# Head-wise fp8 masks, own masks for the last head's second kind, converting loads and a shorter last order in a graph attention kernel

**Profile.** How to read it: one execution, slowest core, us unless ns; L and a number is a source line. 1 busy time by engine, 2 the same in 40 slices (tenths; PEclk the granted TensorE clock), 3 DMA queues, 4 the chain that set the end, 5 groups by cost and what they waited for, 6 DMA issues and landing times.

```text
span 254.0 us, 11557 instructions; the slowest of 8 cores (251.1 to 254.0 us)
## 1 busy us (share of the span) xinstructions
PE 226.9 (89%) x5335; PEld 220.2 (87%) x5335; DVE 230.9 (91%) x328; ACT 213.5 (84%) x197; POOL 18.3 (7%) x32
## 2 busy tenths in 40 slices
PE   1799885899999999999999999999999999649960
PEld 1648775899999999999999999999999999539960
DVE  2579999999999999999999999999999999953785
ACT  2079999998999999999999999999999999941120
POOL 1000007900000000000000000000000000020121
PEclk9999997999999999999999999999999999956996
DMA  5984778355565555566556555666666665000011
GB/s 89 292 301 108 224 176 233 107 172 179 182 188 192 172 174 170 170 174 184 183 179 185 179 176 168 172 173 178 180 191 184 183 172 170 4 0 3 5 45 41
DMA packets 13265, 39.75 MB, mean 156 GB/s; under 512 B 1568, under 2 KB 4000, under 8 KB 13216
## 3 DMA queue, kind: packets, MB, share of 16 engines
q1 hardware_dynamic: 12928, 39.00, 51.7%
q10 hardware_dynamic: 288, 0.00, 0.1%
HBM read 38.47 MB, written 0.52 MB: 154 GB/s over the span
## 4 chain that ended last, share of the span: by engine, by line
ACT 71%; PE 13%; issue 7%; DVE 4%; DMA 3%; SPq 0%; POOLq 0%; ACTq 0%; DVEq 0%; POOL 0%
ACT masks L410 65%; PE ps L361 5%; ACT feat L417 4%; PE ps L341 3%; DMA adj_f<-in_xT 3%; PE ps L365 2%; PE ps L329 2%; ACT hs L423 2%; DVE val L513 1%; ACT L445 1%; DVE masks L509 0%; ACT hs L457 0%; DVE masks L485 0%; POOLq L72 0%; ACTq L406 0%
## 5 line engine op out<-in xcount | busy, mean ns | idle before, releaser
L361 PE MATMUL ps<-feat,masks 128*128 128x66 f16 x4096 | 196.9, 195 | 9.2 <-DVE masks L509 5.7
L361 PEld LDWEIGHTS ps<-feat,masks 128*128 128x128 fp8e4 x4096 | 182.2, 99 | 10.2 <-DVE masks L509 6.5
L410 ACT ACTIVATE masks<-d_rows,s_all 128x1024 fp8e4<-128x1024 f32 x133 | 177.7, 1485 | 0.1
L365 PE MATMUL ps<-feat,adj_f 128*128 128x132 f16 x1024 | 146.5, 225 | 0.7 <-issue 0.7
L485 DVE TENSOR_SCALAR masks<-d_rows,s_all 128x1024 fp8e4<-128x1024 f32 x123 | 97.4, 841 | 0.8 <-ACT d_rows L431 0.8
L509 DVE TENSOR_TENSOR masks<-masks,adj_f 128x1024 f32<-128x1024 f32 x64 | 77.1, 1207 | 1.2 <-issue 1.2
L365 PEld LDWEIGHTS ps<-feat,adj_f 128*128 128x128 fp8e4 x1024 | 67.1, 98 | 0.8 <-issue 0.8
L329 PE MATMUL ps<-w_ext,adj_f 128*128 128x136 f32 x128 | 18.2, 303 | 3.4 <-DMA adj_f<-in_xT 1.9
L329 PEld LDWEIGHTS ps<-w_ext,adj_f 128*128 128x128 f32 x128 | 17.0, 208 | 4.2 <-DMA adj_f<-in_xT 2.2
L520 DVE TENSOR_TENSOR feat<-val,feat 128x1024 f16<-128x1024 f32 x16 | 19.5, 1224 | 0.0
L513 DVE TENSOR_TENSOR val<-hs,wgt_n 128x1024 f32<-128x1024 f32 x16 | 19.5, 1222 | 0.0
(11 more groups left out here) (59 smaller groups left out, 46.1 us busy)
## 6 DMA issues: line engine op xcount, KB each, us to landing
adj_f<-in_adj SPq DMA_DIRECT2D x64, 512.0 KB, 3.9
adj_f<-in_xT SPq DMA_DIRECT2D x8, 512.0 KB, 10.7
xb<-in_x_own SPq DMA_DIRECT2D x1, 512.0 KB, 6.7
out_rows<-hs SPq DMA_DIRECT2D x4, 128.0 KB, 1.8
w_nat<-in_w_nat SPq DMA_DIRECT2D x1, 64.0 KB, 2.6
w_ext<-in_w_t SPq DMA_DIRECT2D x1, 64.0 KB, 2.8
bias_rows<-in_bias SPq DMA_DIRECT2D x1, 64.0 KB, 7.7
att<-in_att_src ACTq DMA_DIRECT2D x1, 0.5 KB, 2.8
```

Of the source, the lines that this page charges most:

```text
L361: pe.matmul(ps[:, t, h * HALF:(h + 1) * HALF], m_f8[:, slot, nodes, h], feat[:, jt, h, level * HALF:(level + 1) * HALF], start=jt == 0 and ...
L365: mm = pe.matmul(ps[:, t, ALONE:SUMS], a_f8[:, slot, nodes, 3], by_level[:, jt, level, 1, :, :], start=False, stop=jt == NT - 1 and level ...
L410: op = act.activation(m_f8[:, i % RING, :, h], d_rows[:, h, :], ACT.Sigmoid, bias=s_all[:, i, h:h + 1], saturate=False)
```

**Starting point.**

| | before |
|---|---|
| time, median of 3 runs | 256.81 us (256.71 to 257.12) |
| the profiled execution's own time | 255.74 us |
| its span, slowest core (4) | 254.0 us |
| spans of the 8 cores | 251.1 to 254.0 us |
| mean granted TensorE clock, core 4 | 0.965 |
| busy: TensorE matmul | 226.9 us (89%) |
| busy: VectorE | 230.9 us (91%) |
| busy: ScalarE | 213.5 us (84%) |
| busy: GpSimd | 18.3 us (7%) |
| chain that ended last, by engine | ScalarE 71%, TensorE 13%, VectorE 4%, DMA 3% |

**Computes.**

```
def _L0_gnn_ref(x, adj_matrix, weight, att_src, att_dst, bias):
    n = x.shape[0]
    heads = att_src.shape[1]
    f_out = weight.shape[0] // heads
    h_prime = (x @ weight.T).reshape(n, heads, f_out)
    alpha_src = jnp.sum(h_prime * att_src, axis=-1)
    alpha_dst = jnp.sum(h_prime * att_dst, axis=-1)
    C = alpha_src[None, :, :] + alpha_dst[:, None, :]
    adj_t = adj_matrix.T[..., None]
    tau = adj_t * jnp.exp(jnp.maximum(0.2 * C, C))
    tau_sum = jnp.sum(tau, axis=1, keepdims=True)
    att_weights = tau / tau_sum
    z = jnp.einsum('mnh,nhf->mhf', adj_t * att_weights, h_prime)
    return z.reshape(n, heads * f_out) + bias
x = _layernorm(x + _L0_gnn_ref(x, adj, ...), axis=-1)
```

**Modification.**

- The masks have a plane of fp8 bytes for each head. ScalarE and VectorE write packed bytes, and TensorE reads packed weights.
- The adjacency is loaded by GpSimd's DMA queue, which converts float32 to fp8 on the way, instead of by SyncE's; its ring lies in the first quarter of the x buffer.
- Masks and adjacency are combined by bitwise AND of int32 words. For the last head a further instruction makes (not mask) AND adjacency, which lies in the next quarter of the x buffer.
- The last head's first kind takes its mask and its second kind takes these masks of its own, each against both levels in one matmul. The second kind over all edges is summed for three heads only.
- LAST_BY_TILE goes from 6 to 2, and ScalarE's share of the comparisons behind tile 8 from 17 to 21 of 32.
- At the end VectorE reads PSUM itself, and ScalarE normalises all but the last two destination tiles.

```diff
-ADJ8 = 1.875
...
-LAST_BY_TILE = 6
+LAST_BY_TILE = 2
...
-ACT_HEADS = (2, 2, 2, 2, 3, 2, 2, 2)
+ACT_HEADS = (2, 3, 2, 3, 3, 2, 3, 3)
...
-    ALONE = HEADS * HALF
-    SUMS = ALONE + HEADS * V
+
+    MERGED, LAST = HEADS - 1, HEADS - 1
+    SHARED = MERGED * V
+    FIRST_KIND = SHARED + HALF
+    SECOND_KIND = FIRST_KIND + SHARED
+    SUMS = SECOND_KIND + FIRST_KIND
...
-        adj_f = sb("adj_f", [P, RING, ND])
-        masks = sb("masks", [P, RING, ND])
+
+
+        x_cols = sb("x_cols", [P, NCH, ND])
+        masks = sb("masks", [P, RING, HEADS, ND], F8)
...
-        q_own = sb("q_own", [P, DT, HEADS])
+        q_own = sb("q_own", [P, DT, HEADS + 1])
...
-        x_cols = adj_f
-        x16 = adj_f[:, :, :].bitcast(BF16).rearrange("p c (n k) -> p c n k", k=2)[:, :, :, 1]
+        minus_mean = sb("minus_mean", [P, DT])
+        shift = sb("shift", [P, DT])
+
+        a_f8 = x_cols[:, :, :].bitcast(F8).rearrange("p c (j n) -> p (c j) n", n=ND)
+        a_words = a_f8.bitcast(I32)
+        m_words = masks[:, :, :, :].bitcast(I32)
...
-        sums = hs_flat[:, 0:DT * SUMS].rearrange("p (t v) -> p t v", t=DT)
-        by_head = sums[:, :, 0:ALONE].rearrange("p t (h q v) -> p t h q v", h=HEADS, q=2)
-        tail = sums[:, :, ALONE:SUMS].rearrange("p t (h v) -> p t h v", h=HEADS)
-        y = hs_flat[:, DT * SUMS:DT * (SUMS + HF)].rearrange("p (t k) -> p t k", t=DT)
-        main = hs_flat[:, DT * (SUMS + HF):DT * (SUMS + HF + HEADS * V)].rearrange("p (t h v) -> p t h v", t=DT, h=HEADS)
-        m_f8 = masks[:, :, :].bitcast(F8).rearrange("p r (n h) -> p r n h", h=4)
-        a_f8 = adj_f[:, :, :].bitcast(F8).rearrange("p r (n h) -> p r n h", h=4)
+        first_kind = ps[:, :, 0:FIRST_KIND].rearrange("p t (h v) -> p t h v", h=HEADS + 1)
+        wanted = ps[:, :, FIRST_KIND:SECOND_KIND]
+        second_kind = ps[:, :, SECOND_KIND:SUMS]
+        both_kinds = ps[:, :, 0:2 * FIRST_KIND].rearrange("p t (q c) -> p t q c", q=2)
+        y = hs_flat[:, 0:DT * HF].rearrange("p (t k) -> p t k", t=DT)
+        main_rows = hs_flat[:, DT * HF:DT * (HF + FIRST_KIND)].rearrange("p (t k) -> p t k", t=DT)
+        main = main_rows.rearrange("p t (h v) -> p t h v", h=HEADS + 1)
...
-            for r in range(NR):
-                slot = r * ROUND % RING
-                if r < RING // ROUND:
-
-                    sp.wait_ge(proj_psum, (r + 1) * ROUND)
-                    sp.wait_ge(x_maxed, (r + 1) * ROUND)
-                    sp.wait_ge(rough_psum, (r + 1) * ROUND)
-                    if r == 0:
-                        sp.wait_ge(d_psum, HEADS * NH)
+
+            sp.wait_ge(x_in[NCH - 1], 16)
+            sp.dma_start(xb[:, :, :], x_own.rearrange("(t p) k -> p t k", p=P)).then_inc(own_in, 16)
+            sp.dma_start(bias_rows[:, :], bias.rearrange("(a n) -> a n", a=1).to_broadcast([P, HF])).then_inc(own_in, 16)
+
+            for k in range(NPART):
+                if k < NPART - 1:
+                    sp.wait_ge(norm_by_scalar, k + 1)
                 else:
-                    sp.wait_ge(tile_used, (r + 1) * ROUND - RING)
-                sp.dma_start(adj_f[:, slot:slot + ROUND, :],
-                             adj[r * ROUND * P:(r + 1) * ROUND * P, :].rearrange("(j p) n -> p j n", p=P)
-                             ).then_inc(adj_in[slot // ROUND], 16)
-                if r == RING // ROUND - 1:
-                    sp.dma_start(xb[:, :, :], x_own.rearrange("(t p) k -> p t k", p=P)).then_inc(own_in, 16)
-                    sp.dma_start(bias_rows[:, :], bias.rearrange("(a n) -> a n", a=1).to_broadcast([P, HF])).then_inc(own_in, 16)
-            for k in range(NPART):
-                sp.wait_ge(norm_done, k + 1)
+                    sp.wait_ge(norm_by_vector, 1)
                 sp.dma_start(out[k * PART * P:(k + 1) * PART * P, :].rearrange("(t p) k -> p t k", p=P),
...
+            def load_edges(r):
+
+                slot = r * ROUND % RING
+                if r < RING // ROUND:
+
+                    c = slot // (RING // 2)
+                    gp.wait_ge(proj_psum, c + 1)
+                    gp.wait_ge(x_maxed, c + 1)
+                    gp.wait_ge(rough_psum, c + 1)
+                    if r == 0:
+                        gp.wait_ge(d_psum, HEADS * NH)
+                else:
+                    gp.wait_ge(tile_used, (r + 1) * ROUND - RING)
+                gp.dma_start(a_f8[:, slot:slot + ROUND, :],
+                             adj[r * ROUND * P:(r + 1) * ROUND * P, :].rearrange("(j p) n -> p j n", p=P)
+                             ).then_inc(adj_in[slot // ROUND], 16)
+
+            for r in range(RING // ROUND):
+                load_edges(r)
...
+            for r in range(RING // ROUND, NR):
+                load_edges(r)
...
                 gp.tensor_scalar(var_eps[:, part(k)], mean_var[:, part(k), 1], EPS, 1.0, ALU.add, ALU.mult).then_inc(rstd_step, 1)
                 gp.wait_ge(rstd_step, 2 * k + 1)
                 gp.tensor_tensor(rstd[:, part(k)], var_eps[:, part(k)], minus_half[:, part(k)], ALU.pow).then_inc(rstd_step, 1)
+                if k < NPART - 1:
+                    gp.wait_ge(rstd_step, 2 * k + 2)
+                    gp.tensor_tensor(shift[:, part(k)], minus_mean[:, part(k)], rstd[:, part(k)], ALU.mult).then_inc(shift_ready, 1)
...
             def products(jt, t):
                 slot, nodes = jt % RING, slice(t * P, (t + 1) * P)
-                for h in range(HEADS):
+                for h in range(MERGED):
                     for level in range(2):
-                        pe.matmul(ps[:, t, h * HALF:(h + 1) * HALF], m_f8[:, slot, nodes, h],
-                                  feat[:, jt, h, level * HALF:(level + 1) * HALF],
+                        pe.matmul(both_kinds[:, t, :, h * V:(h + 1) * V], masks[:, slot, h, nodes],
+                                  feat[:, jt, h, level * HALF:(level + 1) * HALF].rearrange("p (k v) -> p k v", k=2),
                                   start=jt == 0 and h == 0 and level == 0, stop=False, skip_group_check=True)
+                for kind in range(2):
+                    place = kind * SECOND_KIND + SHARED
+                    pe.matmul(ps[:, t, place:place + HALF], masks[:, slot, LAST, nodes] if kind == 0 else a_f8[:, RING + slot, nodes], by_level[:, jt, :, kind, LAST, :],
+                              start=False, stop=False, skip_group_check=True)
                 for level in range(2):
-                    mm = pe.matmul(ps[:, t, ALONE:SUMS], a_f8[:, slot, nodes, 3], by_level[:, jt, level, 1, :, :],
+                    mm = pe.matmul(ps[:, t, SECOND_KIND:SECOND_KIND + SHARED], a_f8[:, slot, nodes],
+                                   by_level[:, jt, level, 1, 0:MERGED, :],
                                    start=False, stop=jt == NT - 1 and level == 1, skip_group_check=True)
...
-                    op = act.activation(m_f8[:, i % RING, :, h], d_rows[:, h, :], ACT.Sigmoid,
+                    op = act.activation(masks[:, i % RING, h, :], d_rows[:, h, :], ACT.Sigmoid,
...
-                act.wait_ge(sums_done, (k + 1) * PART)
-                act.activation(sums[:, part(k), :], ps[:, part(k), 0:SUMS], ACT.Copy).then_inc(sums_out, 1)
+
+            for k in range(NPART - 1):
+                act.wait_ge(shift_ready, k + 1)
+                for t in range(part(k).start, part(k).stop):
+                    op = act.activation(y[:, t, :], y[:, t, :], ACT.Identity, bias=shift[:, t:t + 1], scale=rstd[:, t:t + 1])
+                op.then_inc(norm_by_scalar, 1)
...
-                return dve.tensor_scalar(m_f8[:, i % RING, :, h], d_rows[:, h, :],
+                return dve.tensor_scalar(masks[:, i % RING, h, :], d_rows[:, h, :],
...
-                dve.tensor_tensor(masks[:, slots, :], masks[:, slots, :], adj_f[:, slots, :], ALU.min).then_inc(masks_ready, 1)
+                if r == 0:
+
+                    dve.wait_ge(proj_psum, 4)
+                    dve.wait_ge(rough_psum, 4)
+                dve.scalar_tensor_tensor(out=a_words[:, slice(RING + slots.start, RING + slots.stop), :], in0=m_words[:, slots, LAST, :], scalar=-1,
+                                         in1=a_words[:, slots, :], op0=ALU.bitwise_xor, op1=ALU.bitwise_and).then_inc(left_out, 1)
+                edges = a_words[:, slots, :].rearrange("p j (a w) -> p j a w", a=1).to_broadcast([P, ROUND, MERGED, ND // 4])
+                dve.tensor_tensor(m_words[:, slots, 0:MERGED, :], m_words[:, slots, 0:MERGED, :], edges, ALU.bitwise_and)
+                dve.wait_ge(left_out, r + 1)
+                dve.tensor_tensor(m_words[:, slots, LAST, :], m_words[:, slots, LAST, :], a_words[:, slots, :],
+                                  ALU.bitwise_and).then_inc(masks_ready, 1)
...
-                dve.wait_ge(sums_out, k + 1)
+                dve.wait_ge(sums_done, tiles.stop)
                 if k == 0:
                     dve.wait_ge(q_ready, 1)
-                for t in range(tiles.start, tiles.stop):
```

(68 more changed lines are left out.)

**Outcome.** Run time went up by 2.0%.

The changed kernel takes 261.75 us (median of 4 runs, 260.76 to 262.45), the kernel before beside it 256.76 us. The ratio is 1.0197, with a 95% interval of 1.0149 to 1.0245: 2% slower. Medians are over all executions; a ratio leaves out slow ones, in which one die ran at a lower clock or which took over 1.5% longer than the fastest. The profiled execution took 262.45 us, its slowest core (5) has a span of 260.0 us, and the cores spread much wider than before: 252.5 to 260.0 us instead of 251.1 to 254.0. Cores 2 and 3 had a mean granted clock of 0.84 in all four executions; core 5 had 0.945 in the profiled one.

A forecast was written before the change was run, and what follows sets the result against it. TensorE, VectorE and ScalarE were taken to bound the kernel together, so none gains alone; 4 to 5 us from the masks and about 8 from the tail gave 245.0 us, range 238.0 to 256.0.

The forecast's parts named there:

- The step on VectorE: Mask making on VectorE: 28 fewer comparisons save 22 us, packed bytes perhaps 10, keeping the edges costs 27 more.
- TensorE's step: Main-loop matmuls: 726 columns per destination tile instead of 792, a source tile in about 2.8 us, 12 us over 64 tiles.
- ScalarE's step: Comparisons on ScalarE: 161 instead of 133, about 1.05 us each with packed bytes, 169 us in all instead of 178.
- The strongest rival: ScalarE's 1.34 us belongs to the sigmoid: 161 comparisons cost 216 us, kernel about 282 us; slower had chance 0.15.
- GpSimd's descriptors: Descriptors written by GpSimd may take part of the gain until the last masks from VectorE; no size given.
- The tail: Last mask to end: two tiles held back, four VectorE parts of about 3.5 us, about 19.5 us, 8 less.

**Why the prediction was wrong.**

The forecast was 245 us, with a range of 238 to 256, from about 5 us less until the last masks and about 8 us less behind them. The kernel took 261.75 us, 2% slower than the 256.76 us of before.

**The main cause, which the prediction left out.** The change gives the adjacency loads to GpSimd's queue, and by that SyncE's queue becomes empty: the loads of the core's own rows (512 KB) and of the bias (64 KB), which had stood behind the first eight adjacency tiles and were issued at 38.2 us, are now issued at 18.9 us, just ahead of the first adjacency tile (20.3 us). That tile lands after 13.3 us on the slowest core. VectorE's next instruction needs the tile: VectorE stands for 7.8 us and comes to this instruction 6.5 us later than before (33.7 instead of 27.2). All that follows is late too, up to TensorE's first product, which starts at 50.1 us instead of 41.3. The other 2.4 us come behind the wait: keeping the edges of the first two tiles takes 3.3 us instead of 2.3, and TensorE, idle from 30 to 35 us, does the projection that comes next at a granted clock of 0.50 (35 to 40 us), where the kernel before had 1.00. No term of the prediction's sum stands for the start: it put the new order of the loads at nothing.

With one added wait, so that these two loads go after the first eight adjacency tiles, and nothing else changed, the kernel took 0.9935 of the time before (0.9915 to 0.9956) instead of 1.0197: the place of two loads is worth 2.6%. With the bias alone put behind, the ratio was 1.0049, on a chip where most cores had a granted clock of 0.84 to 0.87. On cores above 0.93 the median span is 255.3 us in the changed kernel, 251.3 with the bias late and 250.4 with both late: the small load that copies one 512-byte row to 128 partitions does most of it. Why so small a load holds the others back so long no run shows.

With only two adjacency loads in flight at first, and both early loads in place, the ratio was 1.0156, little better than 1.0197. Nor did plain loads of a quarter of the bytes, issued by SyncE, free the start: VectorE still waited 4.3 us there. The eight cores wait for different times, 2.9 to 7.9 us for the first tile, and the time is that of the slowest. Hence most of the spread of spans: on the six cores above a clock of 0.93 the first product starts at 44.0 to 50.1 us and the end follows 208 to 210 us later. On cores 2 and 3, at 0.84, it follows after 211.5 to 212.9 us.

The Trainium skill, in DMA: Bandwidth & Descriptors, under Queues, rings and completion order, says that each DMA engine takes turns between the queue rows it has work for, packet by packet. The measurement agrees in that loads of one queue slow those of another: GpSimd's first load, issued a microsecond behind SyncE's two, took 13.3 us to land, and 4.6 us without them. How the engines took turns the trace doesn't show.

**The step on VectorE: three terms, one mis-sized, and the net was nothing.** Forecast were 22 us less for 28 fewer comparisons, perhaps 10 less for packed bytes, and 27 more for keeping the edges. Measured by busy time: packed bytes take the comparison from 0.79 only to 0.75 us, so comparisons save 26 us in all and not 32. The three instructions that keep the edges start 1.53 us apart in sum instead of 1.13 for one, 0.40 us over 64 tiles, 26 us more; that term was right. So the term that was mis-sized is the gain of packed bytes, 4 us instead of 10, and from the first product to the last mask nothing is gained: 185.6 us against 185.4. A run without the extra masks of the last head, with VectorE's keeping in one instruction and 19 instead of 21 of 32 comparisons on ScalarE, had a pace of 2.78 us a tile instead of 3.02. That shows where VectorE's gain went: into the masks of the last head's own, which belong to the step that saves TensorE 66 of 792 columns. With both early loads late and all else as changed it is the same: start +0.6 us against the kernel before, masks +0.1, tail -2.6 on the slowest cores, so that without the start the whole change is worth some 2 us.

**TensorE's step, off the path, its size reached only in a short stretch.** About 2.8 us a tile were forecast. From 230 to 240 us, at full clock and busy throughout, it does 293 matmuls, 80 to a tile, which is 2.73 us. But VectorE and ScalarE deliver a tile every 3.02 us, and TensorE waits for them. In the run with less work on VectorE it was the other way round: TensorE took 2.88 to 2.99 us a tile from its first product to its last, more than the 2.8 forecast, and VectorE waited 12.9 us for it at the end. The masks were ready 10.7 us sooner after the first product, and the tail took 10.0 us longer. What held TensorE back there is not shown.

**ScalarE's step, right.** 161 comparisons take 169.3 us, 1.05 each, as forecast. The strongest rival, that the sigmoid itself costs 1.34 us, is refuted: the instruction has the same function and size in both kernels, and only its output is packed. (By the prediction's own terms, 38 us more and 8 less, this rival would have given about 287 us and not 282.)

**GpSimd's descriptors, named as a risk, cost VectorE nothing in the steady stretch.** With the plain loads, and GpSimd idle, eight tiles took 24.14 us, with the converting ones 24.15. The Trainium skill, in SBUF — State Buffer, under SBUF: two separate sides, describes an exclusive lock on a pair of ports that VectorE and GpSimd share, held for a whole instruction by whichever of the two starts first, for some kinds of instruction. VectorE's pace shows no blocking of that kind beside the descriptor writing. Whether GpSimd was held up no run shows.

**The tail: the mechanism right, one term too small.** Forecast were 19.5 us from the last mask to the end, measured are 24.3 (27.3 before). VectorE waits 2.8 us for TensorE, its four parts take 3.6 to 3.7 us each, the power and the normalisation 2 us: 19.4 us where the kernel before took 25.1, a gain of 5.7. Behind them the span ends 4.9 us after the last normalisation instead of 2.2. So the last normalisation and the store, put at 4 us, took 6.9 with the power, and that is the term that was too small. With the adjacency loaded by SyncE and unconverted the end took 2.3 us, so the 2.7 us come with the converting loads on GpSimd's queue. Whether it is the queue or the conversion, and what passes in this time, the runs don't show. That the shorter hold-back is what shortens the tail is shown by a pair of kernels with both early loads cured: with six tiles held back the ratio was 1.0092, with two 0.9935, each on its own chip, and on cores above a clock of 0.93 the median spans are 254.6 and 250.4 us. From the last mask to the end the first took 27.7 to 28.0 us, the second 22.9 to 24.7.

In sum, on the slowest cores: start +8.9, masks +0.1, tail -3.0, that is +6.0 us of span, where -12 had been forecast.

**What to carry to other kernels.**

When a change takes work off a queue, look at what stood behind it there: those transfers are now issued earlier, and they compete with the loads that the next in-order instruction waits for. Put transfers that only the end needs behind the first ones that the start needs, by an explicit wait. And where three engines are saturated side by side, work taken from one brings nothing where it is paid with as much work on another: compare pace per tile of all three before and after.

**What the runs showed of the hardware.**

- ScalarE's activation of 128 x 1024 to fp8 took 1.34 us with a stride of four bytes and 1.05 us packed; VectorE's comparison 0.79 and 0.75 us. The stride cost ScalarE 0.29 us and VectorE 0.04.
- A load of 64 KB that copies one row of 512 bytes to 128 partitions, issued on all 8 cores at the start, took 6.8 to 13.4 us beside other loads, and 2.8 to 4.1 us behind the first eight adjacency loads. Moving it alone was worth 1.5% by the ratios, and 4.0 us of median span on cores with a granted clock above 0.93.
- A kernel with converting loads on GpSimd's queue ended 4.9 us after its last normalisation, one without them 2.2 to 2.3 us (slowest cores).
- A lower granted clock cost the kernels unequally: on one chip the cores at 0.84 to 0.87 had a median span 1.7 us longer than those above 0.93 in the kernel before (254.2 and 252.6), and 3.7 us longer in the changed kernel with the bias late (255.0 and 251.3).
